# One scaled row of four moved from VectorE to GpSimd in the node stage of a graph layer

### Which function is being tuned?

```python
h = jnp.maximum(_layernorm(x), 0.0)
skip = h @ Wskip + bskip
# rst: softmax-weighted sum of v[src] over the edges of each node (zero for most)
gate = sigmoid(concatenate([skip, rst, skip - rst], -1) @ Wg + bg)
rst = gate * skip + (1.0 - gate) * rst
mu, var = rst.mean(-1, keepdims=True), rst.var(-1, keepdims=True)
rst = (rst - mu) * rsqrt(var + 1e-05) * ln_scale + ln_bias
out = x + where(rst > 0, rst, prelu_alpha * rst)
```

### Which lines change?

GpSimd makes the fourth row of blocks 0 to 167, in two operations (a product with the row's factor, broadcast along the 256 columns, and the addition of `ln_bias`), placed behind the power that gives the factor and ahead of the adding DMA and the gates. VectorE makes three rows of these blocks: rows 0 and 1 at the end of a step, row 2 where row 3 stood. The readers of a finished block (ScalarE's negative part, and VectorE's write of `wy` into the same buffer) wait for GpSimd's row as well. VectorE's and ScalarE's loops make two turns of eight blocks less, and these blocks are unrolled behind them, as GpSimd's already were.

```diff
--- before.py
+++ after.py
@@ -40,6 +40,7 @@
     AHEAD = 5
     FIRST_SLOT = BLOCKS % XS
     MAIN = (BLOCKS - 1 - AHEAD) // XS
+    SHARED = (MAIN - 2) * XS
 
 
     E = src.shape[0]
@@ -231,6 +232,8 @@
         gate_ready = sem("gate_ready")
         yscaled = sem("yscaled")
         u_ready = sem("u_ready")
+        u_half = sem("u_half")
+        u_last = sem("u_last")
         x_added = [sem(f"x_added{s}") for s in range(UD)]
         neg_ready = sem("neg_ready")
         row_ready = sem("row_ready")
@@ -313,6 +316,10 @@
 
             return not isinstance(k, int) or 0 <= k + shift < BLOCKS
 
+        def shared(k):
+
+            return not isinstance(k, int) or k < SHARED
+
         def turns(k, j, n, shift):
 
             if isinstance(k, int):
@@ -432,6 +439,16 @@
                 pool.wait_ge(guarded, n + 1)
                 nc.gpsimd.tensor_tensor(rsqrt2[:, b, lo:hi], rsqrt2[:, b, lo:hi], nhalf[:, lo:hi], ALU.pow).then_inc(rsqrt_ready, 1)
 
+            def scale_last(k, j):
+
+                b, row = j % 2, dense_u(j % UD)[:, (R - 1) * F:R * F]
+                pool.wait_ge(rsqrt_ready, k + 5)
+                if not isinstance(k, int) or k >= UD:
+                    pool.wait_ge(u_stored[j % UD], 16 * turns(k, j, UD, 0))
+                nc.gpsimd.tensor_tensor(row, wy[:, b, R - 1, 0:F], yscale[:, b, R - 1:R].to_broadcast([P, F]), ALU.mult).then_inc(u_half, 1)
+                pool.wait_ge(u_half, k + 1)
+                nc.gpsimd.tensor_tensor(row, row, lnb_bc[:, :], ALU.add).then_inc(u_last, 1)
+
             def gate_squares(k, b):
 
                 pool.wait_ge(egate_ready, k + 1)
@@ -451,6 +468,8 @@
                         if not isinstance(k, int) or k >= 3:
                             pool.wait_ge(u_ready, k - 2)
                     rsqrts(k + 3, (j + 1) % 2, 0 if live(k, 3) else R, 2 * R if live(k, -1) else R)
+                if live(k, -1) and shared(k - 1):
+                    scale_last(k - 1, j - 1)
                 if live(k, -4):
 
                     s = (j - 4) % UD
@@ -726,7 +745,10 @@
                 if live(k, 3):
                     x_stats(k + 3, j + 3)
                 if live(k, -2):
-                    scale_row(k - 2, j - 2, R - 1).then_inc(u_ready, 1)
+                    if shared(k - 2):
+                        scale_row(k - 2, j - 2, R - 2).then_inc(u_ready, 1)
+                    else:
+                        scale_row(k - 2, j - 2, R - 1).then_inc(u_ready, 1)
                 if live(k, 3):
                     x_moments(k + 3, j + 3)
                 if isinstance(k, int) and 0 <= k + 3 - BLOCKS < 2:
@@ -737,6 +759,8 @@
                 if live(k, 0):
                     if not isinstance(k, int) or k >= 2:
                         dve.wait_ge(u_ready, k - 1)
+                        if shared(k - 2):
+                            dve.wait_ge(u_last, k - 1)
                     for half in range(2):
                         dve.wait_ge(ysq_ready, 4 * k + 2 * half + 2)
                         sl = slice(2 * half, 2 * half + 2)
@@ -755,7 +779,7 @@
                     dve.wait_ge(yscaled, 2 * k)
                     if not isinstance(k, int) or k - 1 >= UD:
                         dve.wait_ge(u_stored[s], 16 * turns(k, j, UD, -1))
-                    for r in range(R - 1):
+                    for r in range(R - 2 if shared(k - 1) else R - 1):
                         scale_row(k - 1, j - 1, r)
 
                 if isinstance(k, int):
@@ -834,7 +858,7 @@
                 chain(nc.vector.reduce_sum(head_sel[:, m:m + 1], ident[:, m * D:(m + 1) * D], AX.X))
 
 
-            steady(dve, step, 0, BLOCKS + 3)
+            steady(dve, step, 0, BLOCKS + 3, MAIN - 2)
 
             dve.wait_ge(table_ready, 1)
             chain(nc.vector.reduce_sum(fix_keys[:, 1:2], nat_f[:, 2, 0:TP], AX.X))
@@ -1249,6 +1273,8 @@
                                              accum_out=moments[:, j % 2, R + r, 1:2]).then_inc(ysq_ready, 1)
                 if live(k, -2):
                     act.wait_ge(u_ready, k - 1)
+                    if shared(k - 2):
+                        act.wait_ge(u_last, k - 1)
                     if not isinstance(k, int) or k >= 4:
                         act.wait_ge(row_ready, k - 3)
                     nc.scalar.activation(neg[:, j % 2, :], dense_u((j - 2) % UD), ACT.Relu, scale=-1.0).then_inc(neg_ready, 1)
@@ -1396,7 +1422,7 @@
             x_norm(0, 0)
             x_norm(1, 1)
             relu_transposed(0, 0)
-            steady(act, step, 0, BLOCKS + 2)
+            steady(act, step, 0, BLOCKS + 2, MAIN - 2)
             e_steady(act, e_step, 0, GF + 3)
 
         @block.tensor
```

### Where does the old version spend its time?

One profiled execution on the slowest core, in us unless ns is written; L12 is line 12 of the kernel. 1 busy time (PEld: TensorE's weight loads), 2 busy tenths in 40 slices (PEclk: granted clock), 3 DMA queues, 4 the chain that ended last, 5 costly groups with the idle time before them and its releaser, 6 DMA issues. The chain is left out here.

```text
span 2157.7 us, 41262 instructions
## 1 busy us (share of the span) xinstructions
PE 2016.8 (93%) x9820; PEld 1435.8 (67%) x9820; DVE 2042.7 (95%) x6429; ACT 1777.3 (82%) x4625; POOL 1463.4 (68%) x1793
## 2 busy tenths in 40 slices
PE   5899999999999999999997999999999999999991
PEld 3677777777777777777764666666666766766760
DVE  7899999999999999999997699999999999999986
ACT  4899999999999999999996567776767776767762
POOL 4765656565656565666786568777887888888834
PEclk9999999999999999999998999999999999999995
DMA  4699999999999999999997423333333333333311
GB/s 148 163 279 280 273 277 277 277 278 270 282 286 268 277 271 283 282 270 277 302 287 175 138 94 111 110 113 102 104 111 109 110 110 106 104 111 111 111 67 49
DMA packets 124090, 412.77 MB, mean 191 GB/s; under 512 B 22080, under 2 KB 23444, under 8 KB 123984
## 3 DMA queue, kind: packets, MB, share of 16 engines
q0 software_dynamic: 56976, 177.29, 37.7%
q1 hardware_dynamic: 67008, 234.41, 28.7%
HBM read 259.41 MB, written 155.48 MB: 192 GB/s over the span
## 5 line engine op out<-in xcount | busy, mean ns | idle before, releaser
L1427 PE MATMUL y_ps<-wd_sb,hTe 128*128 128x257 f32 x3136 | 792.7, 395 | 0.0
L1427 PEld LDWEIGHTS y_ps<-wd_sb,hTe 128*128 128x128 f32 x3136 | 567.9, 191 | 150.7 <-issue 84.6
L1210 ACT ACTIVATE xn<-xt,xbias,rsqrt 128x256 f32<-128x256 f32 x784 | 406.6, 589 | 31.0 <-DVE xbias L663 26.5
L433 POOL TENSOR_TENSOR rsqrt<-rsqrt,nhalf 128x8 f32<-128x8 f32 (+1 forms) x200 | 330.7, 1654 | 15.7
L431 POOL TENSOR_TENSOR rsqrt<-moments,guard 128x8 f32<-128x8 f32 (+1 forms) x200 | 44.1, 221 | 372.2 <-DVE moments L654 359.7
L1248 ACT ACTIVATE prodT<-y_ps 128x256 f32<-128x256 f32 x784 | 288.2, 372 | 9.1 <-PE y_ps L1427 9.1
L507 POOL DMA_INDIRECT xt<-in_x,idx_b x197 | 249.8, 1268 | 59.6 <-issue 58.4
L645 DVE BATCH_NORM_STATS2 xstats<-xt 128x6 f32<-128x256 f32 x784 | 273.9, 411 | 4.2 <-DMA xt<-in_x 4.1
L613 POOL DMA_INDIRECT out_rows<-ut,idx_b x197 | 229.4, 1165 | 53.2 <-issue 52.9
L743 DVE TENSOR_TENSOR wy<-y_ps,lns_bc 128x514 f32<-128x514 f32 x392 | 248.0, 673 | 12.1 <-ACT prodT L1248 12.1
L500 POOL DMA_INDIRECT xsrc<-in_x,idx_b x196 | 214.5, 1094 | 59.1 <-issue 54.0
(11 more groups left out here) (196 smaller groups left out, 3906.8 us busy)
## 6 DMA issues: line engine op xcount, KB each, us to landing
xt<-in_x SPq DMA_DIRECT2D x196, 512.0 KB, 6.6
ut<-in_x POOLq DMA_DIRECT2D x100, 512.0 KB, 7.2
out_rows<-ut SPq DMA_DIRECT2D x100, 512.0 KB, 5.7
vs<-in_x POOLq DMA_DIRECT2D x96, 512.0 KB, 6.8
out_rows<-vs SPq DMA_DIRECT2D x96, 512.0 KB, 5.6
states<-acc SPq DMA_DIRECT2D x49, 536.0 KB, 2.9
xt<-in_x,idx_b POOLq DMA_INDIRECT x197
out_rows<-ut,idx_b POOLq DMA_INDIRECT x197, 2.5
```

The lines of the kernel that those rows point to most:

```text
L433: nc.gpsimd.tensor_tensor(rsqrt2[:, b, lo:hi], rsqrt2[:, b, lo:hi], nhalf[:, lo:hi], ALU.pow).then_inc(rsqrt_ready, 1)
L1210: last = nc.scalar.activation(xn[:, b, r * F:(r + 1) * F], xt[:, j % XS, r * F:(r + 1) * F], ACT.Identity, bias=xbias[:, b, r:r + 1], scal ...
L1427: last = nc.tensor.matmul(y_ps[:, r, 0:F + 1], hT[:, b, (C * r + c) * P:(C * r + c + 1) * P], wd_sb[:, c, :], start=False, stop=(c == C - 1))
```

### What were the times without the change?

| | |
|---|---|
| time, median of 3 | 2158.82 us (2158.04 to 2163.52) |
| profiled execution, its own time | 2159.43 us |
| span of the profile | 2157.7 us |
| busy: PE, DVE, ACT, POOL | 93%, 95%, 82%, 68% |
| mean granted clock of TensorE | 0.983 of full speed |

### Did it help?

New time over old: 1.0389, so slower.

The changed kernel takes 2244.12 us (median of 4, 2240.78 to 2245.24), against 2159.19 us for the kernel before on the same chip: the ratio is 1.0389 (95% interval 1.0375 to 1.0403), 85 us slower. The prediction was 2157 us.

A forecast was written before the change was run, and what follows sets the result against it. VectorE and ScalarE were both taken as full at about 5.63 us a block, with ScalarE keeping all its work. The sum was 2158.8 - 2 = 2157 us, range 2151 to 2176.

The forecast's parts named there:

- That a row taken away gives VectorE 67 us of room: Node stage: one scaled row, about 0.40 us, leaves VectorE in each of 168 blocks, giving 67 us of room.
- That ScalarE bounds the stage, so 0 to 3 us come back: ScalarE keeps all its work, about 5.60 of 5.63 us a block; of 5 us idle, 0 to 3 us return.
- That GpSimd's work fits into its idle time: GpSimd's two new operations take about 1.5 us with hand-over, inside its 1.9 us wait per block, 0.4 us over.
- That the later adding DMA and the later row cost nothing: Row ready about 2 us before ScalarE's negative part wants it; added read of x 1.5 us later, slots reused blocks later.
- The way to the other side, 2218 us, by GpSimd slowed beyond its period: VectorE adds 0.43 us per new GpSimd operation: 0.4 us over the period, about 60 us; chance of over 0.3% slower 0.26.

### Why was the prediction wrong?

**The main cause of the 85 us.** GpSimd's two 256-column operations on SBUF ran at the same time as VectorE's scaled rows and its bias (the small operation that ScalarE's normalization waits for), which have two SBUF inputs, and each held the other up. The 128x4 bias went from 0.16 to a median of 0.57 us, and each of three scaled rows from 0.48 to about 0.62 us on average. In a block read from start to start, bias and two rows took 1.76 us where they had taken 0.86: 0.90 us of held-up time against 0.40 us of row saved, 0.50 us lost, beside 0.47 us a block in the whole node stage (79.6 us over 168 blocks); averaged over the blocks between 100 and 1100 us the same stretch grew by 0.40 us, and a block by 0.45. With the same two operations on private buffers that nobody reads, beside VectorE's four rows, the kernel took 2298.58 us; with them moved to where VectorE takes statistics, 2174.20 us (1.0064 of before); with them 4 columns wide and all waits kept, 2154.97 us. So it is shown to be the work's width and its place in time, and not the hand-over of the row.

The Trainium skill, page "SBUF — State Buffer", section "Who interferes with whom", gives a rule: a VectorE instruction with two SBUF inputs contends with a GpSimd instruction that reads SBUF, because its second input comes through the read interface that the two engines share, and the shared ports are locked by one of them rather than split. The traces agree for the two new operations: the 4-column bias ended with GpSimd's product, at 704.86 and 704.85 us, and the product beside the one-input statistics held nobody up (0.61 us and 411 ns). They do not show such a lock for as long as every GpSimd operation lasts. GpSimd's power of 128x8, 1.67 us long and reading SBUF, was already running in 176 of 176 blocks of the kernel before when VectorE's 1024-column join with two SBUF inputs started, with a median of 0.93 us to go, and the join took its usual 1.27 us; a power that started inside a join took 2.53 to 2.75 us, in all six traces. Why the power holds nobody up was not tried.

**That a row taken away gives VectorE 67 us of room (the step that failed).** The prediction subtracted 168 rows at 0.40 us and kept the durations of all other VectorE operations. That put the hold-up of VectorE by GpSimd at nothing; it measured about 0.9 us in the block read above. The bias and the rows grew by more than the row: VectorE stayed at 298.74 busy of 300 us while it completed 786 instead of 900 instructions. An operation moved between these two engines has to be priced on both, once where it runs and once on what it meets.

**That ScalarE bounds the stage, so 0 to 3 us come back.** Nearly right as a bound: with GpSimd's share cut to 4 columns ScalarE was busy 298.79 of 300 us and the kernel gained 0.27% (interval 0.16 to 0.38%). The node stage gave 9.4 us where ScalarE's idle time had promised 5, so the size was too small. In the changed kernel this bound never came into play, because ScalarE waited 54.4 us in 700 for the bias.

**That GpSimd's work fits into its idle time.** Right, and not enough. The two operations took about 0.74 and 0.93 us with the hold-ups, 1.67 us instead of the estimated 1.5, and GpSimd still waited 105.8 us in 700 for VectorE. Room on the engine that takes the work says nothing of the moment at which it takes it: right behind the power, where VectorE comes to the bias and the rows.

**That the later adding DMA and the later row cost nothing.** Right: no wait for them shows in the changed kernel, and the kernel whose product waits for the bias, in which both come later still, took 47 us less.

**The way to the other side, 2218 us, by GpSimd slowed beyond its period.** The time was nearer and the mechanism was its mirror image: GpSimd kept its period with time left, and VectorE was slowed. (Its sum was short, too: two operations with 0.43 us more each, less the 0.4 us left over, are 0.46 us a block and 77 us, not 60.) The evidence was a GpSimd addition of 4 columns that takes 0.20 us alone and 636 ns on average in the kernel before. It was read as a price on GpSimd alone. In the trace before one of them ran from 701.51 to 702.14 us, inside VectorE's rows of 701.22 to 702.49; whatever held up GpSimd there could hold up VectorE once GpSimd ran wide operations, and VectorE had no slack.

**Left open.** In the changed kernel and in all four others what follows the node stage is 5.6 to 8.8 us longer (6.3 us in the changed kernel). In all five VectorE waits there 27 to 31 us in 21 waits for gathered rows, where the kernel before has one such wait of 3.9 us; its waits for ScalarE's key columns fell at the same time, from 28 to about 18 us. What makes the gathers land later was not tried; in the 4-column kernel this stretch takes back 5.9 of the 9.4 us.

### To carry to other kernels

Before moving work from a full VectorE to an idle GpSimd, list which VectorE operations will run beside it and how many inputs each has in SBUF. Beside the one-input statistics a 256-column GpSimd operation met no hold-up here; copies out of PSUM met only GpSimd's 8-column operations, and no hold-up; beside two-input operations the loss was larger than the saving. How long a GpSimd operation lasts is not the measure: the 8-column power of 1.67 us held nobody up, the 256-column product of 0.61 us did. A short GpSimd operation whose mean duration is several times its shortest is a sign of such meetings already in the profile before, and a short operation of the full engine that another engine waits for (here the bias) is where a meeting costs most. If a busy share stays the same while the count of instructions in a stretch falls, compare the durations by group before looking for waits.

### What did the runs show of the hardware?

- The held-up time stands inside the recorded duration of an operation, not as idle time before it: the 128x4 bias went from a median of 156 to 567 ns (longest 604) with almost no idle time before it (1.6 us in all for 114 of them).
- A small operation can be held up by all that is left of a wide one: 0.41 us on the bias of 0.16 us, behind GpSimd's product.
- GpSimd's 128x8 power, 1.67 us, does not hold up a VectorE operation with two SBUF inputs that starts while it runs (1.27 us in 176 of 176 blocks before). Started inside such an operation it is held up itself, to 2.53 to 2.75 us; no other power in the six traces took over 1.8 us.
- The hold-up goes both ways: in the changed kernel the first of the two rows took 0.47 us and the addition, recorded from 704.92, ended at 705.84; in the kernel with private buffers the addition took 1.01 us on average, where it took 0.73 behind the gates.
- GpSimd's 128x256 product took 0.61 us with nothing in its way, and product plus addition with their hand-over from 704.41 to 705.84, 1.43 us, for what VectorE does in one operation every 0.40 us.
